# Moving the first sequence's feed-forward and projection into the second block, and giving each engine its own listed order

**Profile.** The page is one execution under the profiler, slowest core; times in us unless marked ns, Lnnn a source line. Parts: engine busy times, 40 slices in busy tenths (PEclk is TensorE's granted clock), DMA queues, the critical chain, the costliest instruction groups (busy, mean ns, idle before and its releaser), DMA issues.

```text
span 1118.1 us, 6195 instructions; the slowest of 8 cores (1112.1 to 1118.1 us)
## 1 busy us (share of the span) xinstructions
PE 651.1 (58%) x2072; PEld 352.2 (32%) x2072; DVE 786.2 (70%) x862; ACT 604.4 (54%) x450; POOL 236.4 (21%) x96
## 2 busy tenths in 40 slices
PE   4711111369988862699986777857152535455277
PEld 2200000234654442447652443433110212123044
DVE  4699999778999998443644467686975686583432
ACT  1752222037655530112112798894979999999400
POOL 0225555202255443000101103031112030311000
PEclk9755555678999986689997898978565668688579
DMA  8000000020212000201174061000350070000000
GB/s 250 1 0 0 0 0 0 1 76 19 64 50 76 19 1 0 76 2 55 38 121 105 19 76 19 0 1 0 83 50 0 8 68 0 0 1 19 0 1 19
DMA packets 18287, 36.76 MB, mean 33 GB/s; under 512 B 2104, under 2 KB 12864, under 8 KB 17872
## 3 DMA queue, kind: packets, MB, share of 16 engines
q1 hardware_dynamic: 18256, 36.38, 15.3%
HBM read 32.17 MB, written 4.19 MB: 33 GB/s over the span
## 4 chain that ended last, share of the span: by engine, by line
ACT 21%; PE 17%; DVE 12%; issue 6%; DMA 2%; POOL 1%; SPq 1%; DVEq 0%; ACTq 0%
ACT score L1081 4%; ACT score L1076 4%; PE pb L1245 3%; ACT score L1071 3%; ACT score L1086 3%; ACT log_m L1060 3%; DVE n_c L851 2%; ACT L97 2%; PE pb L1257 2%; PE pb L1273 2%; DVE score L837 2%; DMA w<-in_w 1%; POOL score L1127 1%; ACT score L1062 1%; PE pa L1283 1%
## 5 line engine op out<-in xcount | busy, mean ns | idle before, releaser
L1003 ACT ACTIVATE decay<-delta_dx,neg_a 128x511 f32<-128x511 f32 x128 | 81.8, 709 | 136.1 <-DVE state L647 133.6
L1127 POOL TENSOR_TENSOR score<-score,log_m 128x2048 f32<-128x2048 f32 x16 | 73.1, 4566 | 364.1 <-ACT score L1062 364.1
L647 DVE TENSOR_TENSOR_SCAN state<-decay,state 128x2048 f32<-128x2048 f32 x32 | 143.7, 4491 | 1.1
L1245 PE MATMUL pb<-mt,w 128*128 128x512 f32 x256 | 122.4, 614 | 9.9 <-DMA w<-in_w 9.9
L1257 PE MATMUL pb<-w,h 128*128 128x256 f32 x512 | 124.2, 401 | 5.7 <-issue 5.7
L1342 PE MATMUL pb<-score,v_n 128*32 128x512 f32 x256 | 46.2, 887 | 124.6 <-DVE v_n L864 124.6
L1257 PEld LDWEIGHTS pb<-w,h 128*128 128x128 f32 x512 | 103.9, 203 | 28.7 <-issue 14.1
L97 ACT ACT_TABLE_LOAD x58 | 74.4, 1283 | 67.8 <-PEq L441 66.2
L1114 POOL TENSOR_TENSOR y<-y,state 128x1024 f32<-128x1024 f32 x30 | 71.0, 2366 | 132.7 <-DVE state L647 132.7
L851 DVE TENSOR_REDUCE n_c<-score 128x4 f32<-128x2048 f32 x32 | 71.6, 2279 | 35.8 <-ACT score L1086 35.8
L837 DVE TENSOR_SCALAR score<-pa 128x512 f32<-128x512 f32 x128 | 81.0, 683 | 10.9 <-PE pa L1331 9.4
(11 more groups left out here) (201 smaller groups left out, 1107.2 us busy)
## 6 DMA issues: line engine op xcount, KB each, us to landing
w<-in_w SPq DMA_DIRECT2D x32, 512.0 KB, 3.5
q_stack<-qk_parts SPq DMA_DIRECT2D x32, 128.0 KB, 8.3
k_stack<-qk_parts SPq DMA_DIRECT2D x32, 128.0 KB, 8.9
qk_parts<-qk_part SPq DMA_DIRECT2D x2, 1536.0 KB, 5.5
xa<-in_x SPq DMA_DIRECT2D x2, 512.0 KB, 3.4
w_in<-in_w_in SPq DMA_DIRECT2D x1, 1024.0 KB, 7.7
out<-x_res SPq DMA_DIRECT2D x2, 512.0 KB, 2.9
w_gate<-in_w_gate SPq DMA_DIRECT2D x1, 768.0 KB
```

The source lines that it names most:

```text
L647: dve.tensor_tensor_scan(out=flat, data0=decay[:, n % 2].rearrange("p c t -> p (c t)"), data1=flat, initial=0.0, op0=ALU.mult, op1=ALU.add ...
L1003: last = act.activation(decay[:, n % 2, c, 1:], delta[:, c, 1:], ACT.Exp, scale=neg_a[:, c, n:n + 1])
L1127: pool.tensor_tensor(s, s, att["log_m"][:, h % 2], ALU.subtract).then_inc(diff_pool, 1)
L1245: last = pe.matmul(bank, w_1[:, e % 2, k, f * P:(f + 1) * P], mt[:, k], start=k == 0, stop=k == KD - 1)
```

**Timings so far.**

- median of 3 runs (lowest to highest): 1118.66 us (1118.52 to 1120.48)
- span of the profiled execution, slowest core: 1118.1 us
- PE (TensorE) busy: 651.1 us, 58%
- DVE (VectorE) busy: 786.2 us, 70%
- ACT (ScalarE) busy: 604.4 us, 54%
- k_stack loads, issue to landing: 8.9 us (median of 32)

**Task.**

```
x [16, 512, 256]; two sequences on each core
x = x + mamba_moe(ln(x))    # Mamba: D=256, DI=512, 16 states; then 8 experts of width 512, all computed, top 2 weighted
x = x + ffn(ln(x))          # silu(x Wg) * (x Wu) Wd, hidden 768
x = x + attention(ln(x))    # 16 heads of 16
x = x + ffn(ln(x))          # the same weights again
# attention, per head, on 512 x 512 scores:
q, k = l2norm(q), l2norm(k); c = clip(q k^T)
s = (1 + arccos(c)) ** -3.2; n_r, n_c = sums of s over keys, over queries
p = s / (n_r n_c); out = p / sum(p) @ v
```

**Patch.** The steps `ffn 0` and `qkv` of sequence 0, with the write of q and k to DRAM and the load of the first stack, go from the third block into the second, beside Mamba of sequence 1. The stack buffers now last for the whole kernel, the buffer of parts shares its memory with Mamba's input weights, and this feed-forward's gate goes from PSUM through Silu on ScalarE in one pass. The second block waits for the stack before its barrier. The third block starts with attention.

The single list becomes streams (m scores, a angles on ScalarE, o sums and values, x all else), and a string for each engine and block says how that engine takes from them. In the third block TensorE takes the scores of groups 0 and 1 with 16 of the steps of x between, then the values of group 0, and 52 steps of x (the experts' end) before the scores of group 2.

```diff
+def run(engine, block, streams, **parts):
+    for name, *args in weave(engine, block, streams, parts):
+        parts[name](*args)
+def weave(engine, block, streams, parts):
+    queues = {k: [x for x in q if x[0] in parts] for k, q in streams.items()}
+    runs = WEAVE.get(block, {}).get(engine)
+    picks = [k for r in runs.split() for k in r[0] * int(r[1:])] if runs else serial(streams, parts)
+    out = [queues[k].pop(0) for k in picks]
+    assert not any(queues.values()), (engine, block)
+    return out
+WEAVE = {
+    "second": {
...
+        "pe": "x2 l1 x1 l7 x1 l3 x12 l2 x4 l1 x3 l1 x2 l1 x5 l1 x1 l1 x5 l1 x1 l1 x4 l1 x2 l1 x4 l1 x2 l1 x4 l1 "
+               "x1 l1 x5 l1 x2 l1 x4 l1 x2 l1 x1 l2 x2 l1 x1 l1 x4 l1 x1 l1 x5 l1 x1 l1 x3 l3 x1 l1 x2 l1 x2 l1 "
+               "x2 ",
...
+    "third": {
+        "pe": "m3 x1 m3 x1 m7 x2 m2 x1 m1 x1 m2 x1 m2 x1 m2 x3 m2 x1 m2 x1 m2 x1 m2 x1 m1 x1 m1 x22 o1 x1 o1 x29 "
+               "m4 x1 m2 x1 m2 x1 m2 x1 o1 m2 x1 m2 x1 m1 o1 m1 x1 m2 x2 m2 x1 m3 x1 m1 x1 m2 x1 m2 x1 m2 x1 m2 "
+               "x6 o1 x1 o1 x2 o2 x2 m4 x1 m2 x1 m2 x1 m2 x1 m2 x1 m2 x3 m2 x1 m2 x1 m2 x2 m2 x2 m2 x1 m2 x1 m2 "
+               "x1 m4 o1 m2 o1 m16 o1 m14 o5 x19 ",
...
+def attention_streams():
+    groups = 2 * NG
+    make = [("t_make", h, t) for h in range(groups * HG) for t in range(J)]
+    angles, out, loads = [], [], []
+    for g in range(groups):
+        h = g * HG
+        angles += [("t_log", h + hh) for hh in range(HG)] + [("t_diff", h + hh) for hh in range(HG)]
+        angles += [(x, g, hf) for x in ("t_tanh", "t_atan", "t_log1", "t_weigh") for hf in range(2)]
+        out += [("t_sum", g, 0), ("t_sum", g, 1), ("t_keys", g, 0), ("t_sum", g, 2), ("t_sum", g, 3), ("t_keys", g, 1),
+                ("t_values", g), ("t_o_turn", g), ("t_o_norm", g)]
+    rest = moe_steps() + [("stack", 1)] + ffn_steps(0) + qkv_steps() + [("stack", 2), ("stack", 3)]
+    for seq in range(2):
+        rest += [("t_bias", seq), ("t_out", seq), ("t_out_add", seq)] + ffn_steps(1 + seq)
+    return {"m": make, "a": angles, "o": out, "x": rest}
...
+                    if not att and qkv:
+                        sp.wait_ge(stack_loaded, 2 * len(PAIRS) * 16)
...
+                    def ffn_gate(n, m):
+                        w = ffn[n][1]
+                        if w.direct:
+                            tables.use(SILU)
+                            act.wait_ge(gate_mm, n * FH + m + 1)
+                            act.activation(w.g[:, m], w.bank[:, m % w.banks], ACT.Silu).then_inc(gate_taken, 1)
...
-        block_of(mamba_moe_order(True, True), mamba=1, moe=0, direct=True)
+        beside = FfnScratch(h1_flat, pb[:, 0:4], pd, direct=True)
+        block_of("second", {"l": mamba_steps(), "x": moe_steps() + ffn_steps(0) + qkv_steps() + [("stack", 0)]}, mamba=1, moe=0,
+                 direct=True, ffn=((0, beside),), qkv=QkvScratch(0, qk_part_0, h1_flat, mt[:], pf, pd))
...
-        block_of(attention_order(), moe=1, ffn=((0, early), (1, later), (0, later), (1, later)),
+        later = FfnScratch(h1_flat, pb[:, 0:3], pd)
+        block_of("third", attention_streams(), moe=1, ffn=((1, later), (0, later), (1, later)),
+                 qkv=QkvScratch(1, att["qk_part"][:], h1_flat, mt[:], pf, pd), att=att)
```

More of the change, by code:

```diff
@@ L130, in transpose_tokens @@
     return last
[L133 to L154, removed]
@@ L157, in mamba_moe_order @@
[L157 to L168, removed]
-    for n in range(NS):
[L170 to L194, removed]
@@ new lines, in serial, with mamba_steps @@
+def serial(streams, parts):
+    return [k for k in streams for x in streams[k] if x[0] in parts]
+WEAVE = {
+    "second": {
[8 rows of a table added]
+    },
+    "third": {
[12 rows of a table added]
+    },
+}
+def mamba_steps():
+    s = [("x_stats",), ("x_rstd",), ("u_stats",), ("u_norm",), ("ln_turn",), ("in_x", 0), ("in_x", 1), ("conv", 0), ("in_x", 2),
+         ("conv", 1), ("in_x", 3), ("conv", 2), ("gate_mm", 0), ("conv_silu", 0), ("gate_silu", 0), ("gate_mm", 1), ("conv", 3),
+         ("conv_silu", 1), ("gate_silu", 1), ("conv_silu", 2), ("conv_silu", 3), ("x_proj",), ("skip",), ("dt_proj",),
+         ("gate_mm", 2), ("gate_mm", 3), ("sp_exp", 0), ("sp_exp", 1), ("sp_log", 0), ("sp_log", 1), ("sp_inv", 0), ("sp_inv", 1),
+         ("gate_silu", 2), ("gate_silu", 3), ("b_row", 0), ("c_row", 0), ("decay", 0), ("decay", 1)]
+    for n in range(NS):
+        s += [("u", n)]
+        s += [("c_row", n)] if n else []
+        s += [("b_row", n + 1)] if n + 1 < NS else []
+        s += [("scan", n)]
+        s += [("decay", n + 2)] if n + 2 < NS else []
+        s += [("weigh", n)]
+    return s + [("y_gate",), ("out",), ("hand", 0), ("hand", 1)]
@@ L197, in moe_steps @@
 def moe_steps():
[L199 to L202, removed]
+    s = [("w_1_load", 0), ("w_2_load", 0), ("w_1_load", 1), ("w_2_load", 1)]
+    s += [("h_stats",), ("h_rstd",), ("h_norm",), ("logit_mm",), ("logits",), ("rank",), ("route_turn",), ("seed",)]
@@ L203, in moe_steps @@
+    ups = lambda e: [("up", e, f) for f in range(FE)]
+    s += ups(0) + [("w_1_load", 2), ("silu", 0)]
     for e in range(E):
@@ L206, in moe_steps @@
         if e + 3 < E:
-            s += [(0, ("w_1_load", e + 3))]
-        s += [(1.7, ("down", e, j)) for j in range(J)] + [(0, ("mix", e, 0)), (0, ("mix", e, 1))]
+            s += [("w_1_load", e + 3)]
+        s += [("down", e, j) for j in range(J)] + [("mix", e, 0), ("mix", e, 1)]
         if e + 1 < E:
-            s += [(0, ("silu", e + 1))]
+            s += [("silu", e + 1)]
         if e + 2 < E:
-            s += [(0, ("w_2_load", e + 2))]
+            s += [("w_2_load", e + 2)]
     return s
@@ L229, in attention_order @@
-def attention_order():
-    groups = 2 * NG
[L234 to L290, removed]
@@ new lines, in ffn_steps, with qkv_steps @@
+    s = [("ffn_stats", n), ("ffn_rstd", n), ("ffn_norm", n), ("ffn_take", n)]
+    s += [("ffn_gate", n, m) for m in range(FH)] + [("ffn_silu", n)]
+    s += [("ffn_up", n, m) for m in range(FH)] + [("ffn_down", n, j) for j in range(J)]
+    return s
+def qkv_steps():
+    s = [("t_stats",), ("t_rstd",), ("t_ln",), ("t_take",)]
+    for j in range(J):
+        s += [("t_qkv", j)] + ([("t_squares", j - 1)] if j else [])
+    return s + [("t_squares", J - 1), ("t_sizes",), ("t_norm",), ("t_turn", 0), ("t_turn", 1), ("spill",)]
@@ L343, in program @@
         val = sb("val", [NB, J, D])
-        qkp = sb("qk_part", [PARTS, 2 * KD, T], BF16)
+        q_stack = sb("q_stack", [HC, T], BF16)
+        k_stack = sb("k_stack", [HC, T], BF16)
         h1_flat = h1[:].rearrange("p e f t -> p (e f t)")
@@ L445, in program @@
         msb = lambda name, shape, dt=F32: sb(name, shape, dt, mamba_scope)
-        w_in = msb("w_in", [KD, 2 * DI])
+        w_in_xa = msb("w_in_xa", [2 * KD * 2 * DI + 2 * NB * J * D], BF16)
+        words = w_in_xa[:].bitcast(F32)
+        w_in = words[:, 0:KD * 2 * DI].rearrange("p (k c) -> p k c", k=KD)
+        xa = words[:, KD * 2 * DI:].rearrange("p (b j d) -> p b j d", b=NB, j=J)
+        qk_part_0 = w_in_xa[:, 0:PARTS * 2 * KD * T].rearrange("p (n c t) -> p n c t", n=PARTS, t=T)
         w_x = msb("w_x", [C, 6 * NS + DTR])
@@ L470, in gate_bank, with block_of @@
             return pb[:, c] if c < 2 else pa[:, 3 - c]
-        def block_of(order, mamba=None, moe=None, direct=False, ffn=(), qkv=(), att=None, starts=False):
+        def block_of(name, streams, mamba=None, moe=None, direct=False, ffn=(), qkv=None, att=None, starts=False):
             with nc.Block() as block:
@@ L484, in _ @@
                             sp.dma_start(dst, src).then_inc(first_loaded, 16)
-                        for dst, src in ((w_in[:], io["w_in"]), (w_x[:], io["w_x"]), (w_dt[0:DTR, :], io["w_dt"]),
+                        for dst, src in ((w_in, io["w_in"]), (w_x[:], io["w_x"]), (w_dt[0:DTR, :], io["w_dt"]),
                                          (pick[0:6 * NS, :], io["pick"]), (w_op[:], io["w_op"])):
@@ L522, in stack @@
                             rows = slice(n * DH, (n + 1) * DH)
-                            sp.dma_start(att["q_stack"][rows], src[a, i % 2]).then_inc(stack_loaded, 16)
-                            sp.dma_start(att["k_stack"][rows], src[b, KD + i % 2]).then_inc(stack_loaded, 16)
-                    run(order, w_1_load=w_1_load, w_2_load=w_2_load, spill=spill, stack=stack)
+                            sp.dma_start(q_stack[rows], src[a, i % 2]).then_inc(stack_loaded, 16)
+                            sp.dma_start(k_stack[rows], src[b, KD + i % 2]).then_inc(stack_loaded, 16)
+                    run("sp", name, streams, w_1_load=w_1_load, w_2_load=w_2_load, spill=spill, stack=stack)
+                    if not att and qkv:
+                        sp.wait_ge(stack_loaded, 2 * len(PAIRS) * 16)
                     if att:
                         for s in range(NB):
-                            sp.wait_ge(ffn_done, NB + 1 + s)
```

(109 more changed lines are left out.)

105 lines of the change are left out of this document (46 added, 59 removed), and 13 rows, old and new, of the table WEAVE.

**Outcome.** Faster: a run takes 1.2% less time than it did.

| | before | after |
|---|---|---|
| median of 20 runs (lowest to highest) | 1126.21 us (1118.52 to 1155.4) | 1121.32 us (1105.48 to 1174.61) |
| ratio of undisturbed runs | | 0.9882, 95% interval 0.9844 to 0.992 |
| profiled execution: slowest core / core 0 | 1118.1 / 1112.6 us | 1117.8 / 1096.1 us |

In these runs the change makes the kernel 1.2% faster; 1036 us was forecast. The two profiled executions agree within 0.3 us on their slowest cores, though core 0 alone went from 1112.6 to 1096.1 us: in the changed kernel the cores of one execution lie 22 us apart, in the kernel before 6. So the parts are compared on core 0 (mean clock 0.775 before, 0.758 after), and the slow cores by themselves.

A forecast was written before the change was run, and what follows sets the result against it. VectorE was to bound the second block, TensorE the first attention, ScalarE the last. Third block near 500, sequence 1's attention some 270 us later near 770, plus 266: 1036 us, range 1003 to 1070.

The forecast's parts named there:

- the 150 us that stood ahead of the first attention: Third block's start to ScalarE's first scores, 453.68 to 606.69: the change takes these 153 us away from ScalarE's path.
- The second block grows: Second block, VectorE already full: moved work adds 20 to 35 us, bare end some 20 more; third block begins near 500.
- VectorE's added work: Second block: sequence 0's feed-forward and projection, with some expert work, add 20 to 35 us to already full VectorE.
- The bare write and load at the block's end: Second block's end: last turns, DRAM write, 16 issues and stack landing stand bare before the barrier, some 20 us more.
- TensorE limits the first attention: Third block: 64 expert steps, router, scores and values make 150 us before group 2's scores; ScalarE has work for about 100.
- The chain behind the experts: Third block: second sequence's feed-forward and projection, about 45 us each, write and stack 25; sequence 1's attention starts near 770.
- The last 266 us: Sequence 1's attention at ScalarE's own pace and the 72.6 us behind it, left as they are: 266 us.
- The strongest way to the other side: Fixed orders: before sequence 1's attention only about 50 of 398 us lost, second block grows 60: about 1130 us; slower 0.05.

**Why the prediction was wrong.**

**The measured outcome and its main cause.** The kernel became 1.2% faster (ratio 0.9882, 0.9844 to 0.992), not 7%. The forecast took away the 150 us that stood ahead of the first attention and let too little of them come back. They were not idle: between 452 and 606 us TensorE was busy 133.7 of 154 us with matmuls, and the change removes none of them (TensorE busy 651.1 us before, 647.9 after). They came back as a longer second block and a longer first attention. On core 0, from the kernel before to the changed one:

| | us |
|---|---|
| third block's start to group 0's scores: 149.1 to 7.9 | -141.2 |
| third block's start: 451.35 to 523.04 | +71.7 |
| group 0's scores to group 2's: 129.4 to 146.1 | +16.6 |
| group 2's scores to sequence 1's attention: 116.2 to 150.4 | +34.2 |
| from there to the end: 266.4 to 268.7 | +2.2 |
| sum: 1112.6 to 1096.1 | -16.5 |

What did not move is the end of sequence 1's experts, behind which the second sequence's feed-forward and projection stand: it came at 677.65 us before and at 672.00 after. The stretch from the second block's first step to there, then the first step of that feed-forward (line 104) and the write of q and k that ends the projection, in the kernel before (a stretch's row has the busy us of TensorE, its weight loads, VectorE, ScalarE and GpSimd, each with its instructions, then the clock, the DMA share and GB/s):

```profile
223.00:678.00 455.00, 360.14 (x1164) 219.89 (x1168) 329.27 (x382) 200.55 (x206) 95.55 (x41) 0.88 0.21 50
677.65 1.41 DVE L104 BATCH_NORM_STATS2 f_stats<-x_res 128x6 f32<-128x256 f32 x4
...
792.82 0.34 SPq L512 DMA_DIRECT2D qk_parts<-qk_part  x1
```

and in the changed kernel:

```profile
223.00:672.00 449.00, 356.17 (x1186) 218.51 (x1190) 332.86 (x385) 245.97 (x230) 100.39 (x42) 0.86 0.22 51
672.00 1.40 DVE L104 BATCH_NORM_STATS2 f_stats<-x_res 128x6 f32<-128x256 f32 x4
...
786.68 0.34 SPq L474 DMA_DIRECT2D qk_parts<-qk_part  x1
```

TensorE has 360 and 356 us of work up to there, and the two steps behind it take 115 us in both. With half of the experts' matmuls left out the experts ended 25.6 us earlier on one core (662.6 for 688.2) and 43.1 on another (666.2 for 709.2).

The kernel before and the changed kernel on core 0, from the second block's first step to VectorE's last:

```profile
223.00:452.00 229.00, 172.57 (x540) 104.48 (x540) 208.61 (x181) 108.74 (x152) 77.85 (x34) 0.87 0.12 37
```

```profile
223.00:498.00 275.00, 219.16 (x700) 132.73 (x700) 239.69 (x234) 117.92 (x167) 82.25 (x38) 0.86 0.10 32
```

**The second block grows: right in kind, too small.** The third block was put near 500 us and started at 523.0. VectorE's added work was put at 20 to 35 us, and it is 31.1 (208.61 to 239.69). The bare write and load at the block's end were put at 20, and they are 26.4 (last step ended at 496.6, next block at 523.0); with the load made early and the write left out, the third block started 26.1 us earlier and the core finished 29.6 us earlier than a core of the changed kernel at like clock. The step that failed is that VectorE alone would pace the block: its waits for TensorE were put at nothing. VectorE is idle 35 us in place of 20, with the experts beside the first nine scans in place of all sixteen. With half the experts' matmuls left out it was idle 26 in place of 42 us on the same core of another chip, and the third block started at 514.1 in place of 532.4 us. The order at the start of the scans alone is not the reason: with the first product moved 12 us ahead nothing was gained, and the second scan still came at 311 us.

**TensorE limits the first attention: the time was right, the reason half of it.** 150 us to the experts' last matmuls were forecast, 146 measured (523 to 669). But ScalarE was said to have work for only about 100 us there, and it was busy 124.9 of 138, beside TensorE's 131.7: the experts' eight Silus are 15 us, and the table loads around them some 17 (what ScalarE's busy time fell by without them). The time from group 0's scores to group 2's was 146 us on a core at a high clock and 153 to 165 on cores at a lower one, where TensorE alone sets it. With half the matmuls it was 146 us on two cores, beside 153 and 160 of the changed kernel there; so below 146 TensorE is not what holds it. Without the table loads alone it was 159 to 161 us at a low clock, with both 130 and 133. At a high clock the two engines limit this stretch together.

The changed kernel on core 0, that stretch, the next to the projection's last step, and the hole:

```profile
531.00:669.00 138.00, 131.67 (x471) 83.22 (x473) 84.27 (x129) 124.87 (x59) 18.14 (x4) 0.92 0.30 61
669.00:787.00 118.00, 75.43 (x265) 38.41 (x266) 97.38 (x134) 90.57 (x44) 24.29 (x8) 0.83 0.00 1
787.00:827.00 40.00, 14.67 (x67) 7.72 (x69) 20.45 (x36) 10.70 (x5) 0.00 (x0) 0.67 0.60 92
```

**The chain behind the experts: the term that was mis-sized most.** The second sequence's feed-forward and projection were put at 45 us each, and the transfer at 25. From the timeline, the feed-forward takes 57.1 us (672.0 to 729.1), the projection 57.6 (to 786.7), the transfer 26, and 14.6 more pass until ScalarE's first logarithm of group 4: 155 us for 115. Of the 14.6 us, 10 are the place of group 4's scores in TensorE's order, behind group 3's values and the output projection: with the scores put first, group 4 came 140 us behind group 2 in place of 150, but that kernel lost more elsewhere. No engine is full here, and no lightening shortened the stretch: 150 us from group 2 to group 4 with half the matmuls, 152 without the table loads. Why the two steps take 115 us and not 90 is not shown by a run; that they do could be read before, as the kernel before has the same 115 us (677.65 to 792.82). From the third block's start to sequence 1's attention are 304 us; 270 had been said.

**The last 266 us, left as they were: right.** They are 268.7. So core 0's 60 us above the forecast are 23 of the second block, 34 of the first attention with the chain, and 3 of the rest.

**The slowest core was left out of the sum.** The forecast priced an expert's step at full clock, but the slowest core is what is timed: 1117.8 us in the profiled execution, 22 more than core 0. In the stretches where TensorE is full, a lower clock now costs nearly its full price. Core 4 had a clock of 0.81 from 560 to 640 us where core 0 had 1.00, an expert's step took 2.10 us for 1.72, and group 2's scores came 164.6 us behind group 0's for 146.1. The same kernel took 1096.1, 1112.6 and 1135.2 us on cores with mean clocks of 0.758, 0.745 and 0.730; of the kernel before, on the chip of the last two, cores at 0.771 and 0.755 took about 1111 and 1120. On that chip the changed kernel's median was 1137.1 us against 1125.5, so it was 1.0% slower there, and the gain of 1.2% is not safe.

**The strongest way to the other side** was that fixed orders would hold up all behind a late step: the part before sequence 1's attention would lose only 50 us, the second block grow by 60, and the time be 1130 us. On core 0 that part lost 90 us (394.8 to 304.4) and the second block grew by 72. The order of the third block was not the main cost: with the third block in its old order the kernel took 1150.5 us, and from the third block's start to sequence 1's attention 330 us in place of 311 at like clock. It did cost the 10 us of group 4's scores.

**What to carry to other kernels.**

Before a stretch is moved beside another, add its busy time to that of the engine that is second there: work that TensorE did in 134 of 154 us cannot vanish beside a block in which it already does 34 of 40. Where two engines are both near full, relieving one shows little; lighten both in one experiment before either is called innocent, and set each engine's busy time beside the length of the stretch, core by core. A chain of dependent steps that the change leaves alone can be timed in the trace of before: it took 115 us there and again after, where 90 were put. A transfer that the next block's first step needs must not be the last thing in front of a barrier.

**What the runs showed of the hardware that was not expected.**

TensorE's granted clock was not simply at one of its two levels. Core 4 stood at 0.81 for 80 us with TensorE busy without a gap (560 to 640), and the same sixteen matmuls stretched with it, first on core 4, then on core 0:

```profile
583.59 8.57 PE L1226 MATMUL pb<-mt,w 128*128 128x512 f32 x16
```

```profile
575.39 7.03 PE L1226 MATMUL pb<-mt,w 128*128 128x512 f32 x16
```

```profile
560.00:600.00 40.00, 39.95 (x133) 23.77 (x133) 25.03 (x39) 39.80 (x18) 0.00 (x0) 1.00 0.22 66
```

A table load took 1.28 us each of 64 times. The Trainium skill ("ScalarE: Activation LUTs", Table sets: the hidden batching unit) says that identity is in every set. In the run with the identity in the experts it stood without a load of its own under two different tables, and took 1.9 us under either, as the Silu had; that its values were right there this run does not show.
